# Moving copies and row normalisation between engines in an attention block

### Which function is being tuned?

```python
x = x + 0.5 * ffn(layernorm(x))
x = x + attn(layernorm(x))
x = x + 0.5 * ffn(layernorm(x))

def attn(x):
    h = x @ W1 + b1                      # per head: q, k, v of 16 channels each
    w = q @ k.T / 4, causal mask, softmax
    return (w @ v) @ Wp + bp

def ffn(x):                              # gate: softmax(x @ gate_w), top 256 tokens per expert
    ...
```

### What was edited?

Five things are altered in the attention block.

- Values and transposed gate rows go through the score banks, two steps of 1024 columns each, and ScalarE copies them out; before, four steps of 512 columns each went through `bankA` and VectorE.
- The value bias is no longer added to the values. Since the weights of each softmax row sum to one, its product with the output weights is added to the output bias once, in the head, by six matmuls and one addition.
- Normalised rows, of the next batch and of the gate, are made by GpSimd in four steps of two tiles; the head's own stay with VectorE.
- Maximum products are dealt to the sets in whole pairs (the two heads of a pair use different rows of TensorE): the shares of a group, 6, 5, 5, 3, 5, 4, 4, 4, 4, 4, 4 before, are 6, 6, 4 and then 4 throughout, cut at an even place.
- Places of the work beside the sets are moved by one or two sets.

```diff
-        ends = [round(len(products) * sum(sizes[:n]) / sum(sizes)) for n in range(len(sizes) + 1)]
+        ends = [2 * round(len(products) / 2 * sum(sizes[:n]) / sum(sizes)) for n in range(len(sizes) + 1)]
...
-            cut = len(share) // 2
+            cut = len(share) // 4 * 2
...
-    VALUES = [("v", n) for n in range(PAIRS)]
+    NORM = [("norm", n) for n in range(4)]
+    SCALE_ROWS = [("rows", n) for n in range(4)]
+    VALUES = [("v", n) for n in range(2)]
...
-    ROW = [("row", ch, half) for ch, half in TURNS]
+    ROW = [("row", ch) for ch in range(KC)]
...
-    NEXT = {(1, 0): [("load",)], (1, 5): [("stats",)], (1, 6): [("norm",)], (1, 8): X[:2], (1, 9): X[2:],
-            (3, 7): VALUES[0:1], (3, 9): VALUES[1:2], (3, 11): VALUES[2:3], (4, 1): VALUES[3:]}
-    TAIL = {(4, 4): ATT, (4, 5): PROJ[:2], (4, 6): PROJ[2:] + [("send",)], (4, 7): [("gate_stats",)],
-            (4, 8): [("rows",)], (4, 9): ROW, (4, 11): [("gate",)]}
+    NEXT = {(1, 0): [("load",)], (1, 4): [("stats",)], (1, 5): NORM[:1], (1, 6): NORM[1:2], (1, 7): NORM[2:3], (1, 8): NORM[3:],
+            (1, 10): X[:2], (1, 11): X[2:],
+            (3, 9): VALUES[:1], (4, 1): VALUES[1:]}
+    TAIL = {(4, 3): ATT, (4, 4): PROJ[:2], (4, 5): PROJ[2:] + [("send",), ("gate_stats",)], (4, 6): SCALE_ROWS[:1],
+            (4, 7): SCALE_ROWS[1:2], (4, 8): SCALE_ROWS[2:3], (4, 9): SCALE_ROWS[3:], (4, 10): ROW, (4, 11): [("gate",)]}
...
+        def norm_rows(eng, to, x, m, n):
+
+            for t in range(2 * n, 2 * n + 2):
+                last = eng.tensor_scalar(to[:, t, :], x[:, t, :], m.mv[:, t, 0:1], m.rstd[:, t:t + 1], ALU.subtract, ALU.mult)
+            return last
...
+                    elif kind == "norm" and seg is not HEAD:
+                        pool.wait_ge(m1.rstd_ready, b + 2)
+                        norm_rows(pool, xin, xin, m1, a[0]).then_inc(an_ready, 1)
...
+                    elif kind == "rows":
+                        pool.wait_ge(g_.rstd_ready, b + 1)
+                        pool.wait_ge(g_.table_out, 16 * (b + 1))
+                        norm_rows(pool, g_.row[:, :, 0:C], xres, g_, a[0]).then_inc(g_.row_ready, 1)
...
+                    elif kind == "bo":
+                        pe.wait_ge(bv_ready, 1)
+                        k = A.fill(pe, step)
+                        for ch in range(KC):
+                            last = split3(bankA[:, k, 0:C], (bv_hi[:, ch], bv_lo[:, ch]), (wp_hi[:, ch], wp_lo[:, ch]), ch, ch == KC - 1)
+                        last.then_inc(A_filled, 1)
...
-                        k = A.fill(pe, step)
-                        for n in range(2):
-                            last = rows_by(bankA[:, k, n * C:(n + 1) * C], (xT_hi, xT_lo), (wv_hi, wv_lo), 2 * a[0] + n)
-                        last.then_inc(A_filled, 1)
+                        n = beside_bank("v", b, a[0])
+                        ringB.wait_free(pe, n)
+                        for t in range(HT):
+                            last = rows_by(bankB[:, n % 2, t // 2, t % 2 * C:(t % 2 + 1) * C], (xT_hi, xT_lo), (wv_hi, wv_lo),
+                                           HT * a[0] + t)
+                        last.then_inc(B_filled, 1)
...
+                    elif kind == "v":
+                        n = beside_bank("v", b, a[0])
+                        act.wait_ge(B_filled, n + 1)
+                        if seg is HEAD:
+                            act.wait_ge(padded, 1)
+                        ringB.emptied(act.activation(
+                            val[:, HT * a[0]:HT * (a[0] + 1), 0:NH * VW].rearrange("p n (h w) -> p n h w", w=VW)[:, :, :, 0:D],
+                            bankB[:, n % 2, :, :].rearrange("p k (n h d) -> p (k n) h d", n=2, d=D), ACT.Copy))
+                    elif kind == "row":
+                        n = beside_bank("row", b, a[0])
+                        act.wait_ge(B_filled, n + 1)
+                        ringB.emptied(act.activation(g_.xT[:, a[0], :].rearrange("p (k q) -> p k q", k=2), bankB[:, n % 2, :, :], ACT.Copy))
...
-                    elif kind == "v":
-                        k = A.take(dve, step)
-                        ringA.emptied(dve.tensor_tensor(
-                            val[:, 2 * a[0]:2 * a[0] + 2, 0:NH * VW].rearrange("p n (h w) -> p n h w", w=VW)[:, :, :, 0:D],
-                            bankA[:, k, :].rearrange("p (n h d) -> p n h d", n=2, d=D),
-                            bv[:].unsqueeze(1).to_broadcast([P, 2, NH, D]), ALU.add))
...
-                    elif kind == "rows":
-                        gate_rows(g_, dve, b, xres)
-                    elif kind == "row":
-                        k = A.take(dve, step)
-                        ringA.emptied(dve.tensor_copy(g_.xT[:, a[0], a[1] * HALF:(a[1] + 1) * HALF], bankA[:, k, :]))
```

More of the change, by code:

```diff
@@ L937 @@
 class Segment:
-    FILLS = ("x", "qk", "v", "max", "top", "out", "att", "proj", "row", "gate")
+    FILLS = ("x", "bo", "qk", "max", "top", "out", "att", "proj", "gate")
     HIGHS = ("x", "qk", "att")
@@ L963, in __init__ @@
         self.seg, self.ring, self.filled, self.highs = seg, ring, filled, highs
-        assert per_batch[0] % ring.depth == 0, per_batch
         again = (per_batch[0] * b, per_batch[1] * b) if seg.fill_first else (0, 0)
@@ L969, in bank @@
     def bank(self, step):
-        return (self.seg.fill_first + self.seg.fill_place[step]) % self.ring.depth
+        return (self.first + self.seg.fill_place[step]) % self.ring.depth
     def fill(self, pe, step):
@@ L1102, in attention_block @@
     X = [("x", ch, half) for ch, half in TURNS]
-    VALUES = [("v", n) for n in range(PAIRS)]
+    NORM = [("norm", n) for n in range(4)]
+    SCALE_ROWS = [("rows", n) for n in range(4)]
+    VALUES = [("v", n) for n in range(2)]
     ATT = [("att", ch, half) for ch, half in TURNS]
     PROJ = [("proj", t) for t in range(PAIRS)]
-    ROW = [("row", ch, half) for ch, half in TURNS]
+    ROW = [("row", ch) for ch in range(KC)]
     RESIDUAL = {(1, 1): [("residual",)], (2, 0): [("bias",)]}
-    NEXT = {(1, 0): [("load",)], (1, 5): [("stats",)], (1, 6): [("norm",)], (1, 8): X[:2], (1, 9): X[2:],
-            (3, 7): VALUES[0:1], (3, 9): VALUES[1:2], (3, 11): VALUES[2:3], (4, 1): VALUES[3:]}
-    TAIL = {(4, 4): ATT, (4, 5): PROJ[:2], (4, 6): PROJ[2:] + [("send",)], (4, 7): [("gate_stats",)],
-            (4, 8): [("rows",)], (4, 9): ROW, (4, 11): [("gate",)]}
-    HEAD = Segment([("load",), ("weights",), ("stats",), ("split",), ("norm",)] + X + [("ready",), ("qk", 4, 0), ("qk", 4, 1), ("spill", 4)]
+    NEXT = {(1, 0): [("load",)], (1, 4): [("stats",)], (1, 5): NORM[:1], (1, 6): NORM[1:2], (1, 7): NORM[2:3], (1, 8): NORM[3:],
[3 more added lines that the diff above has]
+            (4, 7): SCALE_ROWS[1:2], (4, 8): SCALE_ROWS[2:3], (4, 9): SCALE_ROWS[3:], (4, 10): ROW, (4, 11): [("gate",)]}
+    HEAD = Segment([("load",), ("weights",), ("stats",), ("split",)] + NORM + X + [("ready",), ("bo",), ("qk", 4, 0), ("qk", 4, 1), ("spill", 4)]
                    + [("stack", 4)] + VALUES + [("qk", 5, 0), ("qk", 5, 1), ("spill", 5), ("stack", 5)]
@@ L1118, in attention_block @@
                   + [("weigh", 3, N - 2), ("weigh", 3, N - 1), ("sums", 3, 1), ("out", 3, 1)] + ATT + PROJ
-                  + [("send",), ("gate_stats",), ("rows",)] + ROW + [("gate",)], HEAD)
+                  + [("send",), ("gate_stats",)] + SCALE_ROWS + ROW + [("gate",)], HEAD)
     with ExitStack() as ctx:
@@ L1137, in attention_block @@
         bqk = sb("bqk", [P, HG], F32)
-        bv = sb("bv", [P, NH, D], F32)
+        bv = sb("bv", [P, KC], F32)
+        bv_hi, bv_lo = (sb(n, [P, KC, P], F32R) for n in ("bv_hi", "bv_lo"))
         bo = sb("bo", [P, C], F32)
@@ L1160, in attention_block @@
         masked, ex_used = (sem(n) for n in ("masked", "ex_used"))
+        bv_ready_hi, bv_ready, bo_ready = (sem(n) for n in ("bv_ready_hi", "bv_ready", "bo_ready"))
         att_dve, sp_steps, pool_steps, biased, x2_ready, x2_out = (
@@ L1190, in crosses, with beside_bank @@
             return kt + 1 if kt >= HT * half else 0
+        b_place = {}
+        for seg, b in [(HEAD, -1), *((LOOP, b) for b in range(B - 1)), (END, B - 1)]:
+            for step in seg.steps:
+                if step[0] == "scores":
+                    b_place["scores", nth(step[1], b), *step[2:]] = len(b_place)
+                elif step[0] in ("v", "row"):
+                    b_place[step[0], b, step[1]] = len(b_place)
         def score_bank(g, b, i, p):
-            return 2 * (N * nth(g, b) + i) + p
+            return b_place["scores", nth(g, b), i, p]
+        def beside_bank(kind, b, n):
+            return b_place[kind, b, n]
         def heads(x):
@@ L1210, in attention_block @@
         SPLITS += [(Wp_in[:, k], wp_hi[:, k], wp_lo[:, k]) for k in range(KC)]
-        BIASES = 2 * HG + 2
+        BIASES = 2 * HG + KC + 1
         block = ctx.enter_context(nc.Block())
@@ L1231, in walk @@
```

(67 more changed lines are left out.)

### Where does the old version spend its time?

The page is one execution under the profiler, slowest core; times in us unless marked ns, Lnnn a source line. Parts: engine busy times, 40 slices in busy tenths (PEclk is TensorE's granted clock), DMA queues, the critical chain, the costliest instruction groups (busy, mean ns, idle before and its releaser), DMA issues. The chain is left out here.

```text
span 1832.0 us, 31576 instructions
## 1 busy us (share of the span) xinstructions
PE 1523.9 (83%) x10976; PEld 1106.2 (60%) x10976; DVE 1250.5 (68%) x3664; ACT 636.0 (35%) x1092; POOL 507.1 (28%) x457
## 2 busy tenths in 40 slices
PE   4239999999933889898998889988843799999997
PEld 2238999999933434453445444543332699999997
DVE  6667667777533778778777877776358677676763
ACT  2113333333201155544454445434610333333321
POOL 2023445444341012111211121112100344444443
PEclk9559999999976588998799879986965899999999
DMA  5423443343232243342334233423020243443322
GB/s 184 144 73 82 87 88 74 84 93 69 33 72 60 60 101 77 78 86 86 80 72 81 92 81 68 81 65 69 2 96 22 89 94 89 87 88 75 82 47 29
DMA packets 84990, 142.87 MB, mean 78 GB/s; under 512 B 10816, under 2 KB 69056, under 8 KB 81728
## 3 DMA queue, kind: packets, MB, share of 16 engines
q1 hardware_dynamic: 60096, 106.72, 22.0%
q0 software_dynamic: 24768, 34.62, 11.3%
HBM read 94.64 MB, written 50.59 MB: 79 GB/s over the span
## 5 line engine op out<-in xcount | busy, mean ns | idle before, releaser
L1466 ACT ACTIVATE expo_a<-bankB_a 128x1024 f32<-128x1024 f32 (+3 forms) x384 | 299.2, 811 | 305.9 <-PE bankB_a L1400 303.4
L842 ACT ACTIVATE act_f<-up 128x512 f32<-128x512 f32 x256 | 153.4, 599 | 474.7 <-PE up L777 464.4
L1383 PE MATMUL bankA_a<-sk_a,sq_a 63*128 63x512 f32 (+3 forms) x768 | 252.3, 464 | 62.3 <-DVE first_top_a L1531 20.3
L795 PE MATMUL down<-w_hi,h_hi 128*128 128x256 f32 x1024 | 289.0, 282 | 2.8 <-DVE h_lo L906 2.8
L795 PE MATMUL down<-w_hi,h_lo 128*128 128x256 f32 x1024 | 289.8, 283 | 0.0
L795 PE MATMUL down<-w_lo,h_hi 128*128 128x256 f32 x1024 | 289.6, 283 | 0.0
L1383 PEld LDWEIGHTS bankA_a<-sk_a,sq_a 63*128 63x128 f32 x768 | 120.4, 209 | 248.2 <-DVE first_top_a L1531 103.7
L899 DVE CAST h_hi<-act_f 128x512 fp32r<-128x512 f32 x256 | 112.0, 438 | 221.4 <-ACT act_f L842 211.7
L1308 POOL TENSOR_SCALAR_AFFINE_SELECT expo_a<-expo_a 128x512 f32<-128x512 f32 x128 | 81.4, 638 | 547.0 <-ACT expo_a L1466 547.0
L777 PE MATMUL up<-xs_hi,w_hi 128*128 128x512 f32 x512 | 209.0, 408 | 4.6 <-DVE xs_lo L867 4.6
L795 PEld LDWEIGHTS down<-w_hi,h_hi 128*128 128x128 f32 x1024 | 195.4, 191 | 14.3 <-DVE h_lo L906 4.1
(11 more groups left out here) (172 smaller groups left out, 2325.1 us busy)
## 6 DMA issues: line engine op xcount, KB each, us to landing
w_in<-in_L_ffn_w_dram SPq DMA_DIRECT2D x32, 1024.0 KB, 6.4
sq_a<-q_rows SPq DMA_DIRECT2D x32, 256.0 KB, 5.3
sk_a<-k_rows SPq DMA_DIRECT2D x32, 256.0 KB, 6.9
table<-row_n SPq DMA_DIRECT2D x4, 1056.0 KB, 8.2
table<-row_a SPq DMA_DIRECT2D x4, 1056.0 KB, 4.9
xin<-in_L_attn_x_dram SPq DMA_DIRECT2D x4, 1024.0 KB, 9.6
xin_a<-x SPq DMA_DIRECT2D x4, 1024.0 KB, 6.6
q_rows<-qk_hi_a SPq DMA_DIRECT2D x16, 256.0 KB
```

The source lines that it names most:

```text
L795: last = pe.matmul(down[:, q % 2, 0:C], h[:, b, j, q * P:(q + 1) * P], w[:, eb, j, :], start=(n == 0), stop=(n == len(terms) - 1))
L842: up_ring.emptied(act.activation(act_f[:, j % 2, :], up[:, j % 2, :], ACT.Gelu))
L1383: pe.matmul(bankA[:, k, 0:k1 - k0], sq[rows, g % NS, h % 2, qt * P:(qt + 1) * P], sk[rows, g % NS, h % 2, k0:k1], start=True, stop=True).t ...
L1466: ringB.emptied(act.activation(ex[:, i % NX, p:G:2, 0:HALF - cols(i)], bankB[:, p, :, 0:HALF - cols(i)], ACT.Exp, scale=SCALE))
```

### How long did it take before?

| what | value |
|---|---|
| median of 3 runs | 1831.35 us (1829.33 to 1840.55) |
| profiled execution's own time | 1833.78 us |
| its span | 1832.0 us |
| attention block in it | about 520 to 1225 us |
| TensorE matmul busy, whole span | 1523.9 us (83%) |
| VectorE busy | 1250.5 us (68%) |
| ScalarE busy | 636.0 us (35%) |
| GpSimd busy | 507.1 us (28%) |
| 760 to 800 us: TensorE, VectorE, ScalarE busy of 40 us | 37.07, 31.09, 20.73 us |
| granted TensorE clock there, and in 1040 to 1080 us | 1.00, 0.87 |
| one maximum product of 512 columns alone, at the full clock | 0.40 us |
| one exponential of 128x1024 on ScalarE | 1025 ns |
| output bias added by GpSimd, 128x2048 | 4547 ns |

### What happened to the run time?

New time over old: 1.009, so slower.

| | before | after |
|---|---|---|
| median | 1831.62 us (4 runs) | 1850.59 us (4 runs, 1849.13 to 1850.81) |
| ratio, 95% interval | | 1.009 [1.0063, 1.0116] |
| span of the profiled execution | 1832.0 us | 1847.4 us |

The change made the kernel slower by about 0.9%. The page after, part 1: busy time of each engine and its share of the span.

What follows compares the result with a forecast made beforehand. The prediction took the attention block to be bound by a tight exchange between TensorE and VectorE through three banks that VectorE empties. It summed 1831 - 9 - 5 - 9 + 3 = 1811 us, with a range of 1794 to 1830.

Steps and rivals of the forecast that it cites:

- the clock: Attention block: fewer gaps in TensorE's work leave its clock high, a gain of 5 us.
- 3 us of cost: Last batch's rows, serial on GpSimd, 2 us more, and the folded bias in the head, about 1 us.
- ScalarE's four copies a pass: Loop passes of the attention block: copies of about 1 us each on ScalarE, claimed to be off the path.
- The way to the other side: Attention block: slow GpSimd rows delay masks, shared score banks stall TensorE; 1840 us. Chance of over 1% slower 0.07.
- The serial end: Last batch's rows, made serially on GpSimd, were to cost 2 us more.
- The relief of VectorE: Three loop passes: 12.5 us a pass, 37 us in all, leaves VectorE; a quarter counted as direct gain, 9 us.
- Whole pairs: Maximum products: six of 24 pairs a group were split; at 0.1 us each over 15 groups, 9 us gain.

### Why was the prediction wrong?

The prediction was 1811 us; measured were 1850.59, 0.9% above the kernel before. It expected 23 us of gain (9 from less work on VectorE, 5 from the clock, 9 from whole pairs) and 3 us of cost. The gain was mostly not there (about 4 us by the runs), and the cost was over 20 us, from three causes: copies that hold a score bank (about 11 us), a step of GpSimd ahead of a mask that TensorE needs (about 9 us), and a serial end that is 7.0 us longer in the trace. Each is known only to a few microseconds, so which of the first two is the larger is not shown.

- **A copy from a score bank is on the path (about 11 us).** The prediction called ScalarE's four copies a pass off the path because ScalarE had time. It had, but the thing in short supply was the bank. Values and gate rows took one of two score banks each, and ScalarE freed it only after a copy of 1.02 us. The trace shows 5.9 us of TensorE's waits for these copies by name. With the other two faults mended, moving the copies back to VectorE took the kernel from 1836.8 to 1824.19 us (ratios to the kernel before 1.0035 and 0.9976). That run gave values and gate rows back their old banks, the old engine and the values' old places together, so the bank itself, as against those, is argued from the waits and not shown alone. Half of the 11 us is named by waits; of the rest, 3.9 us in the profiled executions is TensorE's own busy time at a lower granted clock in one pass (0.89 against 0.91), which may be chance.
- **The order of steps on an engine that only helps (about 9 us).** The prediction gave no price to moving steps by one set. Moving the statistics from set 5 to set 4 put GpSimd's wait for them ahead of the mask of set 3, and TensorE waited for it three times, 16.9 us. In the kernel before, that move alone took the ratio to 1.0052 [1.0035, 1.007]; undone in the kernel after, the ratio fell from 1.009 to 1.0043. The PSUM — Partial Sum Buffer page of the Trainium skill (Engine vs sequencer instructions) says that the queues of ScalarE, VectorE and GpSimd are strictly first in, first out; the trace agrees, with GpSimd idle for 10.78 us ahead of a mask whose input had been ready since 683.8 us and which began at 692.79.
- **The way to the other side that the prediction named** had two halves. That shared score banks make TensorE wait for ScalarE came true, and was left out of the sum. That slow row operations delay the masks did not: they took 1.22 us each, but with them in place and the statistics put back TensorE waited for no mask, and without any of them and the statistics early 16.6 us of such waits came. Its 1840 us does not follow from its own terms either: 1811, 5 for the clock and 3 times 5 make 1831; it takes the direct gain of 9 us to be lost too.
- **The serial end was mis-sized.** It was put at 2 us more; the last batch's eight rows took 9.64 us on GpSimd instead of 2.67, 7.0 us more. The step that failed is the duration: 2 us more means 0.58 us an operation, where the prediction's own way to the other side had over 1 us. Put back on VectorE alone, the kernel took 1844.42 us, 3.3 us less by the ratios and 6.2 by the medians.
- **The relief of VectorE (37 us, counted as 9 direct and 5 by the clock) was hardly worth anything.** Moving 20 us of row operations back to VectorE cost about 4 us (1836.8 to 1840.24, intervals overlap), and moving 17 us of copies back made the kernel faster. The prediction itself had seen that TensorE was the limit where this work lay, and still counted a quarter of it. It took 13.9 us for all waits for the reduction; that is one kind of several in the same list, where the second kind alone, for `tops_a`, has 6.7 and 6.2 us more. The granted clock over the whole profiled execution was 0.88 before and 0.881 after.
- **Whole pairs (9 us).** Alone they gave a ratio of 0.9991 [0.997, 1.0011], 2 us. Two products of a pair do run together (0.49 us for two, 0.40 for one), but TensorE's waits for the maxima rose: for `tops_a` from 9.3 to 12.5 us and for the transfer of the finished maxima from 1.9 to 6.7. That the three banks are the reason is likely but not shown.

Added up by ratios: copies 0.59%, statistics 0.47%, serial end 0.08 to 0.18%, less 0.24% that the rest of the change gains, make 0.9 to 1.0%; measured 0.9%. The terms are differences along one row of kernels that ends in the measured one, so that they add up is no separate proof, and each is good to some 5 or 6 us either way. With all three put back, the change gains about 4 us in place of the 23 that were expected.

### What carries over to other kernels?

A shared buffer is a resource like an engine: before work is moved to an idle engine, ask which banks it fills, for how long, and who stands in order behind them. When a step is moved in the list of an in-order helper, look at what lies directly behind it and when its own input comes; here one place earlier cost 9 us. Idle time of VectorE next to a TensorE that is nine tenths busy is a poor thing to buy: weigh each moved operation by the wait it ends, not by its length. And price the serial end of a program by itself: here the slower engine cost its full 7.0 us there in the trace.

### What was not expected of the hardware?

- One normalisation of 128x256 float32 with two operands per partition took 1220 ns on GpSimd and 409 ns on VectorE, a factor of 3.0, while GpSimd's mask of 128x512 took 635 ns in the same kernel. The GPSIMD Engine Reference of the Trainium skill (Engine selection) calls one-input elementwise work on GpSimd roughly line-rate; the measurement differs and decides for this form.
- 16.6 us of added waits of TensorE cost only about 9.5 us of time in the kernel before, and nothing in the profiled execution, where TensorE's busy time fell by 17.6 us at a granted clock of 0.891 in place of 0.88. Waits do not simply add to the time; compare the busy time and the clock as well. That the pauses raised the clock is not shown.
